# Query and key heads placed by DMA instead of transposed, with the step reordered around them

## The diff under test

The product of queries and keys is made with heads in the partitions (weight columns are regrouped on load) and so needs no transposing: ScalarE writes the fp16 high part HI, VectorE the low part LO, and twelve DMAs of SyncE's queue place their rows in QT, every fourth partition of a head's 64. The maxima are collected in MX, turned by two small transposes, copied to MT by VectorE, and two DMAs issued by ScalarE set them as the last row of the heads' 64 rows in QT; first scores use 63 rows, second scores 64. Products of the next item stand at the end of TensorE's step, behind the transposes of the maxima; in the last part the second layer stands between the second scores. x has three buffers in its transposed form, and several PSUM banks, the routing steps and GpSimd's staging are moved to fit. The diff, cut to its core:

```diff
-        xT = two("xT", [P, 4, TOKENS], F16)
-        QS = two("QS", [P, HALVES, 2 * HEADS, SLOT], F16)
+        xT = [sb(f"xT{k}", [P, 4, TOKENS], F16) for k in range(3)]
+        HI = sb("HI", [P, HEADS // 4, TOKENS], F16)
+        LO = sb("LO", [P, HEADS // 4, TOKENS], F16)
+        MX = sb("MX", [P, HALVES, 2, PAIRS], F16)
+        MT = sb("MT", [HEADS, TOKENS], F16)
...
+            def place_heads(g):
+                if g >= 2:
+                    S, n = at(g - 2)
+                    sp.wait_ge(S["s2"].sem, S["s2"].done(n))
+                def place(src, first, term, j):
+                    rows = slice(2 * HD * (2 * (first > 0) + j), 2 * HD * (2 * (first > 0) + j + 1))
+                    blocks = slice(first + PAIRS // 2 * j, first + PAIRS // 2 * (j + 1))
+                    sp.dma_start(QT[g % 2][term:P:TERMS, blocks, :], src[rows]).then_inc(heads_landed[j], 16)
+                sp.wait_ge(G["hi"].sem, G["hi"].done(g))
+                for j in range(2):
+                    for first, term in ((0, 0), (0, 1), (PAIRS, 0), (PAIRS, 2)):
+                        place(HI, first, term, j)
+                    if j == 0:
+                        sp.wait_ge(G["lo"].sem, G["lo"].done(g))
+                    for first, term in ((0, 2), (PAIRS, 1)):
+                        place(LO, first, term, j)
...
+            for g in range(2):
+                transpose_x(g)
+            place_heads(0)
+            for j in range(ITEMS + 2):
+                for g in groups_at(2, j):
+                    rows_to_dram(g)
+                if j + 2 < SEQS:
+                    transpose_x(j + 2)
+                if 0 <= j - 5 < SEQS:
+                    rows_to_all(j - 5)
+                if SEQS <= j + 2 < ITEMS:
+                    transpose_x(j + 2)
+                if j + 1 < ITEMS:
+                    place_heads(j + 1)
+                if j >= SEQS + 2:
+                    store(j - SEQS - 2, j % 2)
...
+            def front_high(g):
+                act.wait_ge(G["qk"].sem, G["qk"].done(g))
+                if g:
+                    for k in range(2):
+                        act.wait_ge(heads_landed[k], 16 * PAIRS * g)
+                nc.scalar.activation(HI[:].rearrange("p a b -> p (a b)"), bank(1, 2)[:, 0:HEADS // 4 * TOKENS], ACT.Copy, scale=1 / WS).then_inc(G["hi"].sem, 1)
...
-            def front_qk(S, n, s):
...
-            def front_last_heads(S, n, s):
...
+            def front_v(g):
+                act.wait_ge(G["v"].sem, G["v"].done(g))
+                if g >= 2:
+                    S, n = at(g - 2)
+                    act.wait_ge(S["o"].sem, S["o"].done(n))
+                nc.scalar.activation(VA[g % 2][:, :, :, 0:HD], v, ACT.Copy, scale=1 / WS).then_inc(G["vs"].sem, 1)
...
+            def place_maxima(g):
+                act.wait_ge(G["mTs"].sem, G["mTs"].done(g))
+                for b in range(2):
+                    row = SLOT * (b + 1) - 1
+                    act.dma_start(QT[g % 2][row:row + 1, 0:PAIRS, :], MT[PAIRS * b:PAIRS * (b + 1), :]).then_inc(maxima_landed, 16)
...
+                place_maxima(j)
+                front_high(j + 1)
+                front_v(j + 1)
...
+            def front_low(g):
+                dve.wait_ge(G["hi"].sem, G["hi"].done(g))
+                nc.vector.scalar_tensor_tensor(LO[:].rearrange("p a b -> p (a b)"), bank(1, 2)[:, 0:HEADS // 4 * TOKENS], 1 / WS,
+                                               HI[:].rearrange("p a b -> p (a b)"), ALU.mult, ALU.subtract).then_inc(G["lo"].sem, 1)
...
-            def split_queries(S, n, s):
...
-            def split_keys(S, n, s):
...
-            def first_heads(S, n, s):
...
             def maxima(S, chunks, n, s, ks):
                 for k in ks:
                     h, h0, nh, w = chunks[k]
                     dve.wait_ge(S["s1"].sem, S["s1"].done(n, k + 1))
-                    dst = QS[s][:, h, h0:h0 + nh, 3 * HD].rearrange("p (i b) -> p b i", b=2)
+                    if k == 0:
+                        dve.wait_ge(G["mT"].sem, G["mT"].done(number(S, n) - 1))
+                    dst = MX[:, h, :, h0 // 2:(h0 + nh) // 2]
                     nc.vector.tensor_reduce(dst, pair_view(2 * (k % 2), nh // 2, w), AX.X, ALU.max, negate=True).then_inc(S["max"].sem, 1)
-            def requeries(S, n, s):
...
+            def rows_of_maxima(g):
+                dve.wait_ge(G["mT"].sem, G["mT"].done(g))
+                if g:
+                    dve.wait_ge(maxima_landed, 32 * g)
+                nc.vector.tensor_copy(MT[:], bank(0).bitcast(F16)[0:HEADS, 0:TOKENS]).then_inc(G["mTs"].sem, 1)
...
-            def front_product(S, n, s, W, col, passes, m):
...
+            def front_heads(g):
+                W, col, passes = weights_of(g)
+                pe.wait_ge(x_landed[g % 2].sem, x_landed[g % 2].done(g - g % 2, 32))
+                for p in range(HEADS // 4):
+                    for i_, (kx, kw, K) in enumerate(passes):
+                        i = mm(bank(1, 2)[:, p * TOKENS:(p + 1) * TOKENS], W[0:K, kw, col + p * P:col + (p + 1) * P], xT[g % 3][0:K, kx, :],
+                               start=(i_ == 0), stop=(i_ == len(passes) - 1))
+                i.then_inc(G["qk"].sem, 1)
+            def front_values(g):
+                W, col, passes = weights_of(g)
                 for h in range(HALVES):
                     for i_, (kx, kw, K) in enumerate(passes):
+                        i = mm(bank(3)[:, h * DIM:(h + 1) * DIM], xT[g % 3][0:K, kx, h * P:(h + 1) * P],
+                               W[0:K, kw, col + 2 * DIM:col + 3 * DIM], start=(i_ == 0), stop=(i_ == len(passes) - 1))
+                i.then_inc(G["v"].sem, 1)
+            def weights_of(g):
+                return (wqkv, 0, PASSES) if g < SEQS else (w1, HIDDEN, BIASED)
...
-            def slots_T(dst, s, blocks):
...
-            def front_T(S, n, s):
...
-                return QT[s][SLOT * (h % 2):SLOT * (h % 2) + SLOT, 4 * (h // 4) + h // 2 % 2]
-            def key_rows(s, h):
-                return QT[s][SLOT * (h % 2):SLOT * (h % 2) + SLOT, 4 * (h // 4) + 2 + h // 2 % 2]
+                                            SEQS + 1: first_products})()
+            def query_rows(s, h, K):
+                return QT[s][SLOT * (h % 2):SLOT * (h % 2) + K, h // 2]
+            def key_rows(s, h, K):
+                return QT[s][SLOT * (h % 2):SLOT * (h % 2) + K, PAIRS + h // 2]
             def front_s1(S, chunks, n, s, ks, causal):
                 for k in ks:
                     half, h0, nh, w = chunks[k]
+                    g = number(S, n)
                     if k == 0:
-                        pe.wait_ge(S["qTs"].sem, S["qTs"].done(n))
+                        pe.wait_ge(heads_landed[0], 16 * PAIRS * (g + 1))
+                        pe.wait_ge(G["lo"].sem, G["lo"].done(g))
+                        pe.wait_ge(G["mTs"].sem, G["mTs"].done(g - 1))
                     if k == 1:
-                        pe.wait_ge(S["kTs"].sem, S["kTs"].done(n))
-                        pe.wait_ge(S["vs"].sem, S["vs"].done(n))
+                        pe.wait_ge(heads_landed[1], 16 * PAIRS * (g + 1))
+                        pe.wait_ge(G["vs"].sem, G["vs"].done(g))
...
-            def front_rT(S, n, s):
+            def front_maxima(S, n, s):
                 pe.wait_ge(S["max"].sem, S["max"].done(n))
-                slots_T(bank(1, 2).bitcast(F16), s, range(HEADS // 2)).then_inc(S["rT"].sem, 1)
+                for h in range(HALVES):
+                    i = nc.tensor.transpose(bank(0).bitcast(F16)[0:HEADS, h * P:(h + 1) * P], MX[:, h].rearrange("p a b -> p (a b)"), ident16[:])
+                i.then_inc(G["mT"].sem, 1)
...
-                        pe.wait_ge(S["rTs"].sem, S["rTs"].done(n))
+                        pe.wait_ge(maxima_landed, 32 * (number(S, n) + 1))
...
+            def causal_step(j, S, chunks, new, mid, back, last):
+            def causal_step(j, S, chunks, new, mid, back, last):
                 causal = S is B_
+                if mid:
+                    n, s = mid
+                    if back:
+                        pe.wait_ge(B_["o2s"].sem, B_["o2s"].done(n - 1))
+                    mid_s2(B_, CAUSAL2, n, s, (0, 1))
+                if last:
+                    turn_rows(*last)
                 if back:
                     project(*back)
+                for g in groups_at(2, j):
                     choice_rows(g)
                 if mid:
                     mid_s2(B_, CAUSAL2, *mid, (2,))
+                if last:
+                    router(B_, *last)
+                if mid:
+                    mid_s2(B_, CAUSAL2, *mid, (3, 4))
                     n, s = mid
                     pe.wait_ge(B_["exp"].sem, B_["exp"].done(n, 4))
                     pe.wait_ge(B_["cut"].sem, B_["cut"].done(n, 1))
                     for g in (0, 1):
                         mid_pv(B_, n, s, P, g, (0,))
+                if last:
+                    n, s = last
+                    pe.wait_ge(B_["lgs"].sem, B_["lgs"].done(n))
```

(159 more changed lines are left out.)

415 lines of the change are left out of this document (92 added, 323 removed).

## What the kernel has to compute

```python
h = tok(x)                                # embedding, one-head attention, two layer norms
h = h + attn(layernorm(h))                # causal, 12 heads
h = h + ffn(layernorm(h))                 # masked experts, attention of 12 heads, GELU layer

# attn
q, k, v = split(x @ W_qkv.T)              # 12 heads of 16
att = softmax(where(causal, q @ k.T * scale, -inf))
out = (att @ v) @ W_proj.T

# ffn
gate, idx = top_k(softmax(x @ w_router.T), cap)     # 4 experts, 128 of 256 tokens each
h = masked_by_choice(layernorm(x)) @ w1.T + b1      # 768 hidden + q, k, v
y2 = concat(gelu(h[:768]), softmax(q @ k.T * scale) @ v)
z = gated_by_choice(y2 @ w2.T + b2)
out = x + z[:192] + z[192:]
```

## The kernel as it stood

| | before |
|---|---|
| median of three runs | 502.82 us |
| profiled execution, its own time | 501.11 us |
| its span in the trace | 499.2 us |
| TensorE busy | 415.5 us (83%) |
| VectorE busy | 338.1 us (68%) |
| ScalarE busy | 262.7 us (53%) |
| GpSimd busy | 230.0 us (46%) |
| granted TensorE clock, mean | 0.947 |
| one exponential of 128x1024 (ScalarE) | 990 ns mean, 88 of them |
| one first-score reduction 128x1024 (VectorE) | 1179 ns mean, 88 of them |
| TensorE busy from 240 to 280 us | 37.60 us of 40 |

### Profiler output for the unedited kernel

One profiled execution on the slowest core, in us unless ns is written; L12 is line 12 of the kernel. 1 busy time (PEld: TensorE's weight loads), 2 busy tenths in 40 slices (PEclk: granted clock), 3 DMA queues, 4 the chain that ended last, 5 costly groups with the idle time before them and its releaser, 6 DMA issues.

```text
span 499.2 us, 10799 instructions
## 1 busy us (share of the span) xinstructions
PE 415.5 (83%) x4122; PEld 307.8 (62%) x4122; DVE 338.1 (68%) x774; ACT 262.7 (53%) x410; POOL 230.0 (46%) x391
## 2 busy tenths in 40 slices
PE   0999898885457889999999976878999999999794
PEld 0877687774444466566567554646767676776564
DVE  4016587688856768888888868668777877774500
ACT  1122555455324464674565452768494956749470
POOL 3733144446541624754764837082625436182323
PEclk9999998798667999999999979899999999999999
DMA  4963000001010001301111012020211112010001
GB/s 144 397 233 111 3 0 1 0 1 21 0 22 1 9 15 24 64 2 22 23 44 24 2 22 64 3 64 3 63 44 40 44 38 68 14 38 18 16 2 33
DMA packets 24950, 21.69 MB, mean 43 GB/s; under 512 B 18499, under 2 KB 22725, under 8 KB 24261
## 3 DMA queue, kind: packets, MB, share of 16 engines
q1 hardware_dynamic: 24132, 19.45, 13.2%
q0 software_dynamic: 768, 1.57, 0.9%
HBM read 15.21 MB, written 1.61 MB: 34 GB/s over the span
## 4 chain that ended last, share of the span: by engine, by line
PE 37%; ACT 9%; issue 8%; DVE 8%; POOL 7%; DMA 2%; SPq 1%; POOLq 0%; DVEq 0%; ACTq 0%
PE PS L1296 30%; ACT PT L774 4%; PE PS L1455 3%; PE PS L1530 2%; PE PS L1326 2%; DMA xT<-XS 2%; ACT QT L765 1%; ACT QS L753 1%; DVE QS L1079 1%; DVE QT L1105 1%; POOL PT L601 1%; DVE bsr L989 1%; POOL X L350 1%; SPq L447 1%; DVE ON L1128 1%
## 5 line engine op out<-in xcount | busy, mean ns | idle before, releaser
L1114 DVE TENSOR_REDUCE QS<-PS 128x4 f16<-128x1024 f32 (+2 forms) x88 | 100.6, 1179 | 28.5 <-PE PS L1296 27.2
L774 ACT ACTIVATE PT<-PS 128x1024 f32<-128x1024 f32 (+1 forms) x88 | 84.1, 990 | 26.6 <-PE PS L1296 26.6
L1296 PE MATMUL PS<-QT 64*128 64x256 f16 (+1 forms) x768 | 64.2, 266 | 9.5 <-ACT PT L774 3.7
L1296 PEld LDWEIGHTS PS<-QT 64*128 64x128 f16 x768 | 24.8, 95 | 47.3 <-issue 24.2
L1296 PE MATMUL PS<-PT,VA 128*32 128x256 f32 (+1 forms) x768 | 49.4, 360 | 3.0 <-POOL PT L601 2.8
L1455 PE MATMUL PS<-ident,QS 128*128 128x128 f16 x576 | 38.6, 223 | 12.2 <-DVE QS L1079 8.6
L524 POOL TENSOR_TENSOR rstd<-rv,half_neg 128x2 f32<-128x2 f32 x24 | 18.1, 755 | 59.9 <-DVE rv L997 59.1
L1455 PEld LDWEIGHTS PS<-ident,QS 128*128 128x128 f16 x576 | 34.3, 100 | 16.2 <-ACT QS L753 7.1
L601 POOL TENSOR_SCALAR_AFFINE_SELECT PT<-PT 128x1536 f32<-128x1536 f32 x16 | 25.4, 1588 | 35.0 <-ACT PT L774 34.9
L791 ACT COPY OT<-PS 96x512 f32<-96x512 f32 x16 | 9.3, 582 | 59.9 <-PE PS L1326 59.9
L671 ACT COPY PT<-PS 97x512 f32<-97x512 f32 x24 | 14.1, 586 | 47.5 <-PE PS L1326 37.5
(11 more groups left out here) (159 smaller groups left out, 918.8 us busy)
## 6 DMA issues: line engine op xcount, KB each, us to landing
w1c_raw<-route_rows SPq DMA_DIRECT2D x8, 512.0 KB, 3.6
fold<-in_fold_l SPq DMA_DIRECT2D x2, 1158.0 KB, 5.7
H<-in_w SPq DMA_DIRECT2D x1, 1536.0 KB, 15.3
out<-h SPq DMA_DIRECT2D x8, 192.0 KB, 2.1
fold<-in_w SPq DMA_DIRECT2D x1, 1344.0 KB, 5.8
fold<-in_fold_r SPq DMA_DIRECT2D x1, 1152.0 KB
w1c_raw<-in_w SPq DMA_DIRECT2D x1, 672.0 KB, 14.9
PT<-in_wqkv SPq DMA_DIRECT2D x1, 576.0 KB, 12.9
```

The costliest lines, as they stand in the source:

```text
L774: nc.scalar.activation(dst, pair_view(6 - 2 * (k % 2), nh // 2, w), ACT.Exp, scale=SCALE).then_inc(S["exp"].sem, 1)
L1114: nc.vector.tensor_reduce(dst, pair_view(2 * (k % 2), nh // 2, w), AX.X, ALU.max, negate=True).then_inc(S["max"].sem, 1)
L1296: return nc.tensor.matmul(out, l, r, start=start, stop=stop, skip_group_check=free)
```

## Timing with the edit

New time over old: 1.078, so slower.

The kernel after takes 541.13 us (median of four runs, 539.54 to 546.69) against 503.15 us before: ratio 1.078, 95% interval 1.070 to 1.087. It is slower by 38 us where 10 us less was forecast, and outside the range.

A forecast was written before the change was run, and what follows sets the result against it. The prediction took TensorE's program order to bind the attention steps. Gains of 7 + 4 us over 8 causal and 7 last-part steps, less 1 us for the first step's exposed placing, gave 493 us, range 478 to 514.

The forecast's parts named there:

- TensorE is relieved of 2.2 us a step, the products keep their size: Attention steps: two small transposes, about 0.15 us, replace TensorE's large ones of 1.50 + 0.83 us; products stay the same size.
- A causal step of 16.5 us: Causal steps, 17.36 us before: relief less 0.7 us for exponentials, 0.3 last reduction, 0.3 landing; 0.9 us less per step.
- The clock falls if the maxima land late: Step boundaries: late maxima drop TensorE's clock, about 1.6 us more in 15 steps beside 1 us of waiting.
- The rival of near 520 us: Whole kernel ends slower if late maxima drop TensorE's clock at each boundary; near 520 us, chance of slower 0.31.
- A step of the last part gains 0.6 us: Last part, 22.19 us a step: second layer fills the scores' gaps, waits for last reductions cost some 1.6 us; gain about 0.6.
- The twelve placing DMAs land in time: Placing DMAs have a whole second-score phase in which to land; only the first step's placing is exposed, 1 us.

## Looking back

### Why the prediction was wrong

The main cause: with the products moved to the step's end TensorE stands idle while ScalarE, GpSimd and VectorE work ahead of it, and what was taken off it is lost again to the clock. Between the two traces its idle time grew by 45.0 us, from 83.7 to 128.7, and the span by 45.6; its busy time did not shrink, 416.1 us against 415.5. The causal steps have 34 us of that growth. That the moved products are what left TensorE idle is read from the diff and the waits; no run put them back. (A step runs from the transposes of one item's maxima to those of the next item's.)

The largest part of it that the runs isolate is VectorE's. The new order makes an item's routing ranks in one piece, ahead of the first reduction of scores and beside GpSimd's causal cut, which holds them up; TensorE then waits for the reductions (2.1, 4.7 and 2.9 us in items 6 to 8) and goes on at half the clock. These three steps took 73.5 us instead of 59.1. Two edits show it, both on a kernel whose x comes by plain DMAs instead of transposing ones, which took 545.2 us where the kernel before took 501.5. With each rank over 16 of 256 tokens the three steps took 61.9 us and the kernel 528.8. With the ranks at full size and the cut over 8 of its 128 columns they took 59.5 and the kernel 518.3, 26.9 less, while the same cut in the kernel before took 8.4 us off, with what the plain DMAs do there. Extra matmuls in TensorE's gaps left the three steps at 74.8. So it is the meeting of ranks and cut that costs; no run put the ranks back into their old places.

The steps of items 1 to 4, in which the new order runs no rank, lost still more: they took 89.4 us instead of 71.7, at a mean granted clock of 0.81 instead of 0.98. In item 1 TensorE waits 5.8 us because GpSimd comes late to its cuts, the staging of x now standing ahead of them; in the other three it waits again and again for 1.0 to 2.1 us, for exponentials, cut or the step's last copy, and its clock falls. With plain DMAs these four steps took 92.2 us, with the short cut 85.9, with the extra matmuls 86.4. No run brought them near 71.7, so what holds them is in part read from the trace and not shown.

- *TensorE is relieved of 2.2 us a step, the products keep their size.* Right: the transposes of 1.50 + 0.83 us became 0.28 us, the product of queries and keys took 1.81 us, and in the one causal step at the full clock (item 5) TensorE was busy for 14.35 us against 16.60 in a step of before. But it is not a gain by itself. Over the whole kernel TensorE was busy for 416.1 us against 415.5, because 632 fewer matmuls ran at a mean clock of 0.874 instead of 0.947.
- *A causal step of 16.5 us.* This is the step that failed. Its sum added 0.7 us for the exponentials, 0.3 for the last reduction and 0.3 for the landing of the maxima, and put the ranks on VectorE, the cut on GpSimd, ScalarE's last copy and the loss of clock at nothing. In item 5, with the clock at its full level and no ranks, the added waiting was 2.6 us (3.32 idle against 0.75) where 1.3 were priced: above all 1.25 us ahead of the attention sums and 1.17 us at the step's end, for ScalarE's last copy. The step took 17.67 us, no shorter than the 17.3 to 18.5 us of before. The cut alone does not make it so: with the cut over 8 columns the exponential ended the wait ahead of the sums, after 1.01 us, and the step took 17.68 us. The other six causal steps took 20.8 to 25.3 us, by the ranks, the waits and the clock told above, for which the sum had no term.
- *Ranks were not thought of.* The diff moves the ranks of all four experts of an item ahead of its first reduction. In item 6 that block lasted from 272.98 to 280.36 us, with single ranks at 1.85 and 1.75 us instead of 0.47, and TensorE waited 2.12 us for the reductions behind it, in another step 4.7 us. With the cut over 8 columns the block of the same ranks began at 265.72 us and ended at 269.15.
- *The clock falls if the maxima land late.* Half right, and in the wrong place. The waits for the rows of the maxima came to 3.4 us in the whole trace, and the step's end was mostly held by ScalarE's last copy (13.5 us in 14 waits), not by the DMA. Yet the clock fell in most steps: in item 6 waits of 1.17, 1.35 and 1.40 us followed each other within 9 us, and the sums after the last ran at the level of 1.2 GHz, 1.93 us instead of 1.07. The Trainium skill, "TensorE: Matmul & The Clock Gate", section "A second HAM failure mode: psum-queue depth-cycling", tells of short idle times between groups of matmuls that make the clock swing; this trace agrees, with no wait above 1.40 us ahead of that fall. Extra matmuls that nobody reads, put into the gaps, took 14.1 us off, so the lost clock had a price. The rival of near 520 us was thus of the right kind and too small, since it had no ranks in it; its own terms, 1.6 us and 1 us of waiting in each of 15 steps less the forecast gain of 10, add up to about 532 us.
- *A step of the last part gains 0.6 us.* Mis-sized. Undisturbed steps took 22.0 us against 21.9 before. The second layer does fill the gaps of the second scores, but the waits for the last reduction (1.32 us), the heads' copy (0.59) and the step's last copy (0.89) make 2.8 us where 1.6 were priced. What lies behind the last mark grew from 31.6 to 37.4 us; why was not run.
- *The twelve placing DMAs land in time.* Right: their median landing was 2.0 us after the issue, and no wait of TensorE was put down to them.

With the cut, the ranks and the clock all relieved at once the kernel was 1.4% slower than before (0.4% to 2.5%). That remainder is not settled; the steps of items 1 to 4, the part behind the last mark and an undisturbed step that is no shorter than before fit it, but no run isolates it.

### What to carry to other kernels

Work that stands between two stages of a chain covers what the other engines do between them, small operations too; before it is moved out, list every engine's operation on that stretch (here exponential, cut, reductions, ranks, the step's last copy), not only the one that feeds the mover. Time taken off the busiest engine was worth nothing here, where the freed time fell into waits of one to two microseconds that a second engine ends, and it cost the clock on top. When an engine's work is pulled together into one block, look at what the neighbours run at that moment. And when an edit removes what a wait is put down to, look at what ends the wait then: here it was the exponential, and the time came from elsewhere.

### What the runs showed of the hardware that was not expected

An operation of VectorE from SBUF to SBUF beside GpSimd's cut does not share with it but waits it out: a rank of 16 columns took 1.60 us beside a cut of 1.55 us, and the next one 0.23; ranks of 256 columns took 1.75 to 1.85 us beside the cut and 0.47 between cuts; an operation on two columns (L1015, at 253.77 us) took 1.40 us beside the cut and 0.17 elsewhere. A reduction that reads PSUM, at 257.06 us beside the cut, kept its 1.22 us. The Trainium skill, "SBUF — State Buffer", section "SBUF: two separate sides", says that the port pair which VectorE and GpSimd share is held by one of them for a whole instruction; the traces agree in this, but the rank's record starts 0.02 us ahead of the cut's and it was the rank that waited.
